# A two-layer transformer kernel: the first norm moves into the distance attention, whose first batch begins with one block of keys

**Trace summary.** How to read it: one execution, slowest core, us unless ns; L and a number is a source line. 1 busy time by engine, 2 the same in 40 slices (tenths; PEclk the granted TensorE clock), 3 DMA queues, 4 the chain that set the end, 5 groups by cost and what they waited for, 6 DMA issues and landing times. The chain is left out here.

```text
span 2884.7 us, 29004 instructions
## 1 busy us (share of the span) xinstructions
PE 2529.3 (88%) x10104; PEld 1201.0 (42%) x10104; DVE 1811.5 (63%) x2559; ACT 1896.6 (66%) x1277; POOL 1777.0 (62%) x807
## 2 busy tenths in 40 slices
PE   4789899989899999999897476789999999999997
PEld 2333343434343433333332253345545444544454
DVE  6667676767776777767574474556555655555552
ACT  0699999999999999999999231233333333333343
POOL 0277777777777777777777322254646564655664
PEclk8899999999999999999998676899999999999998
DMA  4212121121221311212010012322122222212210
GB/s 135 57 46 70 36 71 45 40 79 36 52 70 37 86 34 40 79 36 66 25 23 0 8 36 64 71 45 62 34 62 50 56 50 45 51 45 48 53 23 19
DMA packets 87315, 143.02 MB, mean 50 GB/s; under 512 B 15219, under 2 KB 20851, under 8 KB 87171
## 3 DMA queue, kind: packets, MB, share of 16 engines
q1 hardware_dynamic: 87170, 141.17, 20.4%
HBM read 37.68 MB, written 27.28 MB: 23 GB/s over the span
## 5 line engine op out<-in xcount | busy, mean ns | idle before, releaser
L498 POOL TENSOR_TENSOR da_sums<-da_sums,da_weights 128x1024 f32<-128x1024 f32 x448 | 1069.3, 2387 | 171.2 <-ACT da_weights L473 134.2
L578 DVE TENSOR_SCALAR da_weights<-da_scores 128x1024 f32<-128x1024 f32 x512 | 624.6, 1220 | 371.3 <-PE da_scores L419 369.5
L1505 ACT ACTIVATE ca_weights<-ca_scores 128x512 f32<-128x512 f32 (+3 forms) x640 | 310.0, 532 | 645.7 <-PE ca_scores L1463 360.2
L434 PE MATMUL da_mixed<-da_weights,da_values 128*64 128x512 f32 x2048 | 592.6, 661 | 145.6 <-ACT da_weights L473 145.4
L1609 POOL TENSOR_TENSOR ca_sums<-ca_sums,ca_weights 128x1024 f32<-128x1024 f32 (+3 forms) x264 | 520.5, 1972 | 300.6 <-ACT ca_weights L1505 295.3
L418 PE MATMUL da_scores<-da_q_high,da_k_both 128*128 128x512 f32 x1024 | 516.1, 504 | 10.3 <-DMA da_q_low<-da_aux 6.0
L463 ACT ACTIVATE da_weights<-da_weights 128x4096 f32<-128x4096 f32 x128 | 456.3, 3614 | 100.9 <-DVE da_weights L578 100.6
L1660 DVE TENSOR_REDUCE ca_maxima<-ca_found 128x1 f32<-128x512 f32 (+3 forms) x640 | 368.5, 606 | 186.3 <-PE ca_found L1386 115.7
L471 ACT ACTIVATE da_weights<-da_weights,da_eps 128x4096 f32<-128x4096 f32 (+1 forms) x96 | 464.8, 4842 | 0.4
L473 ACT ACTIVATE da_weights<-da_weights 128x4096 f32<-128x4096 f32 (+1 forms) x96 | 457.0, 4761 | 9.1 <-ACT da_weights L471 0.4
L419 PE MATMUL da_scores<-da_q_low,da_k_both 128*128 128x512 f32 x1024 | 416.7, 407 | 0.0
(11 more groups left out here) (165 smaller groups left out, 2491.9 us busy)
## 6 DMA issues: line engine op xcount, KB each, us to landing
k_store<-da_top SPq DMA_DIRECT2D x128, 128.0 KB
da_k_both<-k_store SPq DMA_DIRECT2D x32, 512.0 KB
da_q_high<-da_top SPq DMA_DIRECT2D x128, 128.0 KB
ca_k_both<-ca_top SPq DMA_DIRECT2D x128, 128.0 KB, 2.3
ca_q_high<-ca_top SPq DMA_DIRECT2D x128, 128.0 KB, 2.3
k_store<-da_rest SPq DMA_DIRECT2D x64, 128.0 KB
da_q_low<-da_rest SPq DMA_DIRECT2D x64, 128.0 KB
ca_k_both<-ca_rest SPq DMA_DIRECT2D x64, 128.0 KB, 2.3
```

What stands on the lines that cost most here:

```text
L434: last = pe.matmul(mixed[rows, t % 2, :], values[:, p % 2, c, rows], weights[:, u % RING, half * QB:(half + 1) * QB], start=c == 0, stop=c ...
L498: pool.tensor_tensor(total, total, weights[:, u % RING, :], ALU.add).then_inc(summed, 1)
L578: dve.tensor_scalar(weights[:, g % RING, :], scores[:, g % 2, :], -2.0, 0.0, ALU.mult, ALU.max).then_inc(clipped, 1)
L1505: act.activation(weights[:, g % RING, h, c0:QB], scores[:, k % BANKS, c0:QB], ACT.Exp, scale=SCALE).then_inc(weighed, 1)
```

**Timings so far.**

| | before |
|---|---|
| median of 3 runs | 2888.38 us |
| the profiled execution | 2886.83 us |
| its span in the profile | 2884.7 us |
| TensorE busy | 2529.3 us, 88% of the span |
| VectorE busy | 1811.5 us, 63% |
| ScalarE busy | 1896.6 us, 66% |
| GpSimd busy | 1777.0 us, 62% |
| distance attention, its first load to its last addition to x | 21.93 to 1623.57 us |

**Reference program.**

```python
# first sublayer: distance attention, 16 heads, 64 wide
P = X @ W_in + b_in                      # X is the normed x; P holds Q, K, V, G of each head
Q, K, V, G = split(P)
d = sqrt(max(q2 + k2 - 2 * Q @ K.T, 0))  # (16 heads, 2048, 2048)
W = (1e-4 + d) ** -2
W = W / (1e-4 + sum(W, axis=-1))
x = x + ((G * (W @ V)) merged over heads) @ W_out + b_out
...
# second sublayer: its weights w_gate, w_up, w_down are first quantised
scale = max(max(abs(block of 16)) / 6, 1e-12)
w = nearest_fp4(block / scale) * scale
```

**Modification.** The separate load, norm and bias stages are gone. The attention loads x in four blocks of 512 rows and norms each by itself, with scratch in ring slots that the units reach later; ScalarE's first batch is split into 4, 4 and 8 units. Ahead of the first unit stand the first two blocks' norm, the first key block, the first query block and the second key block; the norm of blocks 2 and 3, the other key blocks and the value blocks follow between the first units. The first pair's keys are moved straight to their place. GpSimd adds the bias row in four pieces in step 1. The weights are quantised after the last scores, in steps 32 and 33, in slots 8 to 11.

```diff
-    BATCH = 16
-    SPANS = (4, 4, 8)
+    BATCHES = (4, 4, 8) + (16,) * (STEPS - 1)
+    SPANS = {4: (4,), 8: (4, 4), 16: (4, 4, 8)}
...
-    FP4_PLACE, FP4_LEVEL = RING - 4, RING - 1
+    FP4_PLACE, FP4_LEVEL = 8, 11
+    FP4_BEHIND = TOTAL - RING + FP4_LEVEL - FP4_PLACE + 1
...
     def ahead():
-        pieces = []
-        for b in range(BLOCKS):
-            pieces += [("K", 0, b), ("NK", 0, b), ("V", 0, b)]
-        return pieces + [("Q", 0), ("NQ", 0)]
+        return [("K", 0, 0), ("Q", 0), ("NK", 0, 0), ("NQ", 0), ("K", 0, 1), ("NK", 0, 1)]
 
     def pieces_of(s):
+        if s == 0:
+            return {2: ("K", 0, 2), 4: ("NK", 0, 2), 6: ("K", 0, 3), 8: ("NK", 0, 3), 9: ("V", 0, 0), 10: ("Q", 1),
+                    11: ("V", 0, 1), 12: ("V", 0, 2), 13: ("NQ", 1), 14: ("V", 0, 3)}
+        if s == 1:
+            return {0: ("K", 1, 0), 2: ("NK", 1, 0), 5: ("K", 1, 1), 7: ("NK", 1, 1), 9: ("Q", 2), 11: ("NQ", 2),
+                    13: ("V", 1, 0), 14: ("V", 1, 1)}
...
# sync: keys of the first pair (the rest and the norm rows likewise)
+                    if p == 0:
+                        sp.dma_start(k_both[rows, half, kind, cols].bitcast(F32),
+                                     top[rows, :].bitcast(F32)).then_inc(k_loaded[b], 16)
+                    else:
+                        sp.dma_start(k_store[p % 2, rows, half, kind, cols],
+                                     top[rows, :].bitcast(F32)).then_inc(k_stored[b], 16)
...
+        sp.dma_start(identity, constants[0][1]).then_inc(loaded_c, 16)
+        load_x(0)
+        load_w(0)
+        load_x(1)
         sp.dma_start(table[:, :], table_in).then_inc(loaded_t, 16)
+        load_x(2)
+        load_x(3)
...
+        store_k_top(0, 0)
+        store_k_rest(0, 0)
+        move_q_top(0)
+        move_q_rest(0)
         sp.wait_ge(primed, 1)
+        store_k_aux(0, 0)
+        move_q_aux(0)
...
+        sp.wait_ge(mixing, FP4_BEHIND)
+        sp.wait_ge(summed, FP4_BEHIND)
+        for n, (parts, width) in enumerate(FP4_SHAPES):
+            sp.dma_start(weights[0:parts, FP4_PLACE + n, 0:width], fp4_in[n]).then_inc(fp4_loaded, 16)
+        sp.wait_ge(fp4_chain, FP4_PARTS * len(FP4_SHAPES))
+        for n, (parts, width) in enumerate(FP4_SHAPES):
+            sp.dma_start(fp4_out[n], weights[0:parts, FP4_PLACE + n, 0:width]).then_inc(fp4_stored, 16)
+        sp.wait_ge(fp4_stored, 48)
...
# tensor
+        flip(0)
+        run_piece(("K", 0, 0))
+        run_piece(("Q", 0))
+        flip(1)
+        run_piece(("NK", 0, 0))
+        run_piece(("NQ", 0))
+        run_piece(("K", 0, 1))
+        run_piece(("NK", 0, 1))
         pe.wait_ge(primed, 1)
-        pe.wait_ge(loaded_t, 16)
-        for piece in ahead():
-            run_piece(piece)
         for s in range(STEPS + 2):
             for c in range(UNITS):
                 g = s * UNITS + c
+                if g in (2, 3):
+                    flip(g)
...
# scalar
+        for b in range(BLOCKS):
+            act.wait_ge(have_moments, 4 * b + 4)
+            act.activation(std[:, 4 * b:4 * b + 4], moments[:, 4 * b:4 * b + 4, 1], ACT.Sqrt,
+                           bias=ln_eps).then_inc(have_std, 1)
+            act.wait_ge(have_flipped, 4 * b + 4)
+            act.activation(xnT[:, b * QB:(b + 1) * QB], mixed[:, b % 2, :], ACT.Copy).then_inc(have_xnT, 1)
...
# vector
+        def wait_moved(piece):
+            before = user_before(piece)     # the key or query block that had the scratch before
...
+        normalise(0)
+        normalise(1)
+        dve.wait_ge(loaded_w[0], 16)
+        keys_high(0, 0)
+        keys_rest(0, 0)
         queries_high(0)
         queries_rest(0)
+        dve.wait_ge(loaded_t, 16)
+        rank_four(("NK", 0, 0), add_k, keep_k)
         rank_four(("NQ", 0), add_q, keep_q)
+        keys_high(0, 1)
+        keys_rest(0, 1)
+        normalise(2)
+        rank_four(("NK", 0, 1), add_k, keep_k)
+        normalise(3)
...
+                if s == STEPS and c < 4:
+                    quantise_some(4)
+                if s == STEPS and c >= 7:
+                    quantise_some(2)
```

More of the change, by code:

```diff
@@ L179, in distance_attention @@
     fp4_stored = sem("fp4_stored")
-    block = ctx.enter_context(nc.Block())
+    loaded_c = sem("loaded_c")
+    loaded_x = [sem(f"loaded_x{b}") for b in range(BLOCKS)]
+    have_stats = sem("have_stats")
+    have_moments = sem("have_moments")
+    have_std = sem("have_std")
+    have_rstd = sem("have_rstd")
+    have_rows = sem("have_rows")
+    have_flipped = sem("have_flipped")
+    have_xnT = sem("have_xnT")
+    row_added = sem("row_added")
+    block = ctx.enter_context(nc.Block())
+    identity, bias_rows = constants[0][0], constants[1][0]
+    xn = weights[:, 14:16, :].rearrange("p s (t e) -> p (s t) e", e=E)
+    stats = weights[:, 18, QB:QB + 6 * TILES].rearrange("p (t s) -> p t s", s=6)
+    moments = weights[:, 18, QB + 128:QB + 128 + 2 * TILES].rearrange("p (t s) -> p t s", s=2)
+    std, rstd = weights[:, 18, QB + 192:QB + 208], weights[:, 18, QB + 208:QB + 224]
+    ln_eps = weights[:, 18, QB + 224:QB + 225]
+    SCRATCH_FROM = 16
+    shared = tuple(t[:, :] for t in (full, square, top, rest, aux))
+    in_ring = (weights[:, 18, 0:QB], weights[:, 17, QB:2 * QB], weights[:, 16, 0:QB].bitcast(F32R),
+               weights[:, 16, QB:2 * QB].bitcast(F32R), weights[:, 17, 0:QB].bitcast(F32R))
     sel_k, sel_q = table[:, 0:P], table[:, P:2 * P]
@@ L218, in bank_of, with user_before, scratch_of, keys_there @@
         return side_at[piece] % 2, side_at[piece] // 2
+    projected = [piece for piece in side_at if piece[0] in "KQ" and piece != ("Q", 0)]
+    def user_before(piece):
+        n = projected.index(piece)
+        return projected[n - 1] if n else None
+    def scratch_of(piece):
+        return in_ring if piece in (("Q", 0), ("NQ", 0)) else shared
+    def keys_there(p):
+        return 16 * (K_STORES + K_LOADS * p)
     @block.sync
@@ L253, in store_k_aux @@
                 rows = slice((1 - half) * DH, (1 - half) * DH + AUX)
-                sp.dma_start(k_store[p % 2, rows, half, 1, cols],
-                             aux[rows, :].bitcast(F32)).then_inc(k_stored[b], 16)
+                if p == 0:
+                    sp.dma_start(k_both[rows, half, 1, cols].bitcast(F32),
+                                 aux[rows, :].bitcast(F32)).then_inc(k_loaded[b], 16)
+                else:
+                    sp.dma_start(k_store[p % 2, rows, half, 1, cols],
+                                 aux[rows, :].bitcast(F32)).then_inc(k_stored[b], 16)
         def load_k(p, b):
             cols = slice(b * QB, (b + 1) * QB)
-            sp.wait_ge(k_stored[b], 16 * K_STORES * (p + 1))
-            if p >= 1:
-                sp.wait_ge(scored, ((p - 1) * BLOCKS + 3) * UNITS + 4 * b + 4)
+            sp.wait_ge(k_stored[b], 16 * K_STORES * p)
+            sp.wait_ge(scored, ((p - 1) * BLOCKS + 3) * UNITS + 4 * b + 4)
             sp.dma_start(k_both[:, :, 0, cols].bitcast(F32), k_store[p % 2, :, :, 0, cols]).then_inc(k_loaded[b], 16)
@@ L270, in move_q_top @@
         def move_q_top(s):
+            top = scratch_of(("Q", s))[2]
             sp.wait_ge(q_rounded, s + 1)
@@ L284, in move_q_aux @@
         def move_q_aux(s):
+            aux = scratch_of(("NQ", s))[4]
             wait_used(("NQ", s))
@@ L289, in move_q_aux, with load_x @@
                              aux[rows, :].bitcast(F32)).then_inc(q_loaded[s % 2], 16)
-        sp.dma_start(table[:, :], table_in).then_inc(loaded_t, 16)
[L292 to L296, removed]
+        def load_x(b):
+            sp.dma_start(x[:, 4 * b:4 * b + 4, :],
+                         x_in[b * QB:(b + 1) * QB, :].rearrange("(t p) e -> p t e", p=P)).then_inc(loaded_x[b], 16)
+        sp.dma_start(identity, constants[0][1]).then_inc(loaded_c, 16)
+        load_x(0)
+        load_w(0)
+        load_x(1)
+        sp.dma_start(table[:, :], table_in).then_inc(loaded_t, 16)
+        load_x(2)
+        load_x(3)
+        sp.wait_ge(loaded_c, 16)
+        for tile, source in constants[1:]:
+            sp.dma_start(tile, source).then_inc(loaded_c, 16)
+        load_w(1)
+        load_o(0)
+        load_o(1)
+        store_k_top(0, 0)
+        store_k_rest(0, 0)
+        move_q_top(0)
+        move_q_rest(0)
         sp.wait_ge(primed, 1)
-        for b in range(BLOCKS):
+        store_k_aux(0, 0)
+        move_q_aux(0)
+        for b in range(1, BLOCKS):
             store_k_top(0, b)
@@ L301, in _ @@
             store_k_aux(0, b)
[L302 to L309, removed]
+        move_q_top(1)
+        move_q_rest(1)
+        move_q_aux(1)
+        store_k_top(1, 0)
+        store_k_rest(1, 0)
+        store_k_aux(1, 0)
+        for s in range(1, STEPS):
             p, j = divmod(s, BLOCKS)
@@ L342, in claim, with flip @@
             return side[:, bank, :], side_full[bank]
+        def flip(b):
+            if b == 0:
+                pe.wait_ge(loaded_c, 16)
+            if b >= 2:
```

(152 more changed lines are left out.)

19 lines of the change are left out of this document (10 added, 9 removed).

**Outcome.** The edit saved 1.1% of the run time.

The changed kernel takes 2853.43 us (median of 4 runs, 2851.58 to 2854.84) against 2888.5 us beside it: a ratio of 0.9888, 95% interval 0.9873 to 0.9903. That is some 35 us less. The forecast was 50 us less.

A forecast was written before the change was run, and what follows sets the result against it. ScalarE was taken to set the attention's pace: dense start 97, less first root at 39, less 5 for table loads, gave 53 us; less 3 for starving, 50 us, hence 2838 us, range 2826 to 2854.

The forecast's parts named there:

- ScalarE sets the pace of the later attention: Distance attention, 300 to 1500 us: ScalarE's roots waited only 29.1 us, so an earlier start passes on almost one for one.
- The first square root: ScalarE's first root in the changed attention, forecast to start near 39 us, after norms, projection, VectorE operations and moves.
- small first batches: ScalarE's batches of 4, 4 and 8 units: two more pairs of table loads, about 5 us.
- the quantisation would stay hidden: Attention's end: thirty operations, 22 us or less, placed where VectorE idled 17.50 us and GpSimd still sums for 19.40 us.
- keep ScalarE fed while later key blocks arrive: Start of the attention: batches of 4, 4 and 8 were to give ScalarE work while later key blocks arrive.
- starving "in the first step": First 16 units: 3 us taken off the 53 us gain for ScalarE lacking input.
- 97: Kernel before: ScalarE's start near 97 us if dense, from a fourth piece ending near 112 and four pieces totalling 14.5 us.

**Why the prediction had the right direction and 15 us too much gain.**

The forecast was 2838 us, 50 us less than before; the change gave 35 us. **The main cause of the 35 us**: the first block of clipped scores is ready 45.7 us earlier (77.97 to 32.26 us), because only part of the norm, the first query block and the first two key blocks stand ahead of it, and no longer the whole norm, four key and value blocks and the quantisation; 13.3 us of this are given back, because the first 16 units now take 43.3 us to make where they took 30.0; the next 16 take about as long as before (44.8 and 43.9 us), though for another reason: before, TensorE waited 5.9 us in them for ScalarE's weights, and now it was busy 39.7 of the 43.9 us. Unit 31 is clipped 33.3 us earlier, and ScalarE's last exponential ends 33.1 us earlier.

- That ScalarE sets the pace of the later attention, so that an earlier start passes to the end, held: 33.3 us of gain when unit 31 is clipped are still 33.1 us at ScalarE's last exponential. So close a match is partly luck: from unit 31 to the next sublayer the profiles of this study differ by up to 4 us.
- The first square root was put near 39 us, and began at 41.13; an execution with the same first steps and a higher granted TensorE clock began it at 38.38.
- That the small first batches cost about 5 us of table loads is right (four loads of 1.28 us). With one whole first batch the next sublayer began 3.4 us later, within that spread, and the ratio to the kernel before was the same (0.9889), so they are worth little on balance.
- That the quantisation would stay hidden held (0.6 us of it shows), though its size was wrong: 22 us at most was forecast, and its thirty operations were busy 38.5 us, against 14.2 us before.
- **The step that failed**: "keep ScalarE fed while later key blocks arrive", with 3 us taken off for starving "in the first step". The 3 us came from no row, and the second 16 units were given none. ScalarE stopped for clipped units for 15.7 us, 3.55 in the first 16 units and 12.2 in the next 16. With 15.7 in place of 3, and 41 in place of 39, the sum is 97 - 41 - 5 - 16 = 35 us.

What the forecast left out first is that ScalarE is not the only engine near its limit. It needs 45.7 us for a dense step of 16 units (its first two batches before ended at 141.9 and 187.6 us); TensorE and VectorE, taking turns, needed 43.9 us to make the second 16 units. Whoever brings ScalarE forward by more than its makers come forward has it wait for them. Before, the long first batch hid this: ScalarE spent 29 us on logarithms and exponentials while the next units were made.

Which engine makes it slow was tested. In the second 16 units it is TensorE: with 5.9 us of VectorE's work taken away there, these units still took 43.0 us; with 7.3 us of TensorE's taken away, 39.5. With both taken away, and the VectorE work on the later key blocks in the first 16 units too, the next sublayer began 12.0 us earlier and the ratio to the kernel before went from 0.9888 to 0.9847. That is most of the missing 15 us; unit 31 was clipped 12.6 us earlier, 6.8 us of it won in the second 16 units and 5.5 in the first, and of these 5.5 some 1.8 are TensorE's higher clock.

In the first 16 units no engine is full (VectorE was busy 33.0 and TensorE 30.5 of 43.3 us), and two things make them long. One is TensorE's clock, which the forecast left out: an execution with the changed kernel's own first steps at a granted clock of 0.91 took 39.1 us there, and the changed kernel's profile 43.3 at 0.80. Two runs without most of VectorE's work on the later key blocks shared their instructions there, and took 32.9 us at 1.00 and 37.8 at 0.86. The other is that VectorE work: taking TensorE's busy time out of the comparison, it costs an estimated 3 to 4 us of the 13.3 us that the first 16 units grew by, and the low clock another 6 to 7 against the full clock. The rest, and why the clock was low in one execution and high in another, stay open.

**What to carry to other kernels.**

An engine that is 97% busy in the steady state can hide another that is nearly as full behind it (here TensorE at 92%, both from 260 to 1500 us of the changed kernel). When the start of a pipeline is moved forward, work out when the last unit of the first rounds is *made*, engine by engine, and not only when the first one is; the gain is no more than the smaller of the two shifts. And work that is moved from ahead of a loop into its first rounds isn't free there if the engines that carry it also feed the pacing one. Before an experiment's gain in such a stretch is put down to its edit, compare the granted clock and TensorE's busy time in that same stretch: here the same instructions differed by 4.2 and 4.9 us, more than the edit was worth.

**What the runs showed of the hardware.**

Ten of VectorE's fifteen quantising operations with two inputs in SBUF stretched beside GpSimd's sums, nine of them three and a half to five times; the five others fell where GpSimd was idle and kept their time. The multiplication of 88 by 512 values took 0.69 us before, with GpSimd idle, and 2.53 us at 1541.74 us, in the middle of GpSimd's sums; a two-step `tensor_scalar` on 88 by 32 values, with one such input, went from 0.18 to 2.29 us. GpSimd's eight sums went from 19.40 to 19.98 us. An operation of VectorE that read PSUM in the same stretch, on 128 by 512 values, took its usual 0.67 us. The Trainium skill, "SBUF — State Buffer", section "Who interferes with whom", has a rule for this: a VectorE instruction with two SBUF inputs and a GpSimd instruction that reads SBUF contend, and whichever comes second waits for the whole of the other. The trace agrees for the operations with two inputs: the stretched ones last about as long as one of GpSimd's sums (2.4 us). The rule as given here does not cover the `tensor_scalar` with its one input.

The granted TensorE clock differed between executions of the same instructions. Over the changed kernel's first 16 units it was 0.80 and 0.91 as a mean, a mixture of its two levels, 1.2 and 2.4 GHz; the same 104 products kept TensorE busy for 30.5 and 26.8 us, and the stretch took 43.3 and 39.1 us. With less VectorE work beside them, two more executions ran them at 0.86 and 1.00, busy for 28.7 and 24.1 us, in 37.8 and 32.9 us. In this stretch TensorE had gaps in which it waited for VectorE and for moves; in the second 16 units, with TensorE busy nine tenths of the time, the clock was 0.96 in both of the first two executions, and these took 43.9 and 43.8 us.
